# A transformer block with experts: the last 512 rows leave in blocks of 256, 128 and 128, the last stage's orders are made anew, and the first expert weights are loaded ahead of a wait

**Trace summary.** One profiled execution on the slowest core, in us unless ns is written; L12 is line 12 of the kernel. 1 busy time (PEld: TensorE's weight loads), 2 busy tenths in 40 slices (PEclk: granted clock), 3 DMA queues, 4 the chain that ended last, 5 costly groups with the idle time before them and its releaser, 6 DMA issues. The chain is left out here.

```text
span 1639.2 us, 27561 instructions
## 1 busy us (share of the span) xinstructions
PE 1420.2 (87%) x9147; PEld 711.3 (43%) x9147; DVE 1300.1 (79%) x2659; ACT 1093.7 (67%) x2253; POOL 536.3 (33%) x628
## 2 busy tenths in 40 slices
PE   3799999999999999999999999999999853999400
PEld 2455555554555443443344333433344232888300
DVE  5778888888898999999999999999999134565355
ACT  4067677677677467777777777778777731999444
POOL 6035435435435322330132402323132416000374
PEclk9589999999999899999999999999999965999855
DMA  6504232232242222213221213102210125788322
GB/s 186 157 14 133 83 102 70 75 112 61 75 117 55 74 77 68 78 51 91 71 67 54 67 52 80 55 33 69 70 46 33 59 81 165 214 256 245 103 64 71
DMA packets 108159, 148.96 MB, mean 91 GB/s; under 512 B 13525, under 2 KB 63453, under 8 KB 108017
## 3 DMA queue, kind: packets, MB, share of 16 engines
q1 hardware_dynamic: 102588, 137.99, 29.1%
q0 software_dynamic: 4096, 8.40, 1.8%
q10 hardware_dynamic: 1332, 0.81, 0.2%
HBM read 78.70 MB, written 67.13 MB: 89 GB/s over the span
## 5 line engine op out<-in xcount | busy, mean ns | idle before, releaser
L487 ACT ACTIVATE at_probs<-at_b 128x512 f32<-128x512 f32 (+3 forms) x1792 | 865.8, 558 | 377.7 <-PE at_b L424 372.9
L603 DVE TENSOR_REDUCE at_mx<-at_a 128x1 f32<-128x512 f32 (+3 forms) x1664 | 992.0, 660 | 75.0 <-PE at_a L406 40.7
L424 PE MATMUL at_b<-fq,km 64*128 64x512 f32 (+3 forms) x1792 | 668.0, 437 | 16.8 <-ACT at_probs L487 13.2
L401 PE MATMUL at_a<-km,fq 64*128 64x512 f32 (+2 forms) x1664 | 549.1, 453 | 24.5 <-DMA fq<-rest 14.8
L424 PEld LDWEIGHTS at_b<-fq,km 64*128 64x128 f32 x1792 | 295.4, 186 | 403.1 <-ACT at_probs L487 340.2
L437 PE MATMUL at_pv<-at_probs,at_vst 128*32 128x512 f32 (+3 forms) x3584 | 440.4, 564 | 0.0
L401 PEld LDWEIGHTS at_a<-km,fq 64*128 64x128 f32 x1664 | 273.7, 190 | 123.8 <-DVE at_mx L603 81.2
L763 POOL TENSOR_SCALAR_AFFINE_SELECT at_probs<-at_probs 128x512 f32<-128x512 f32 x128 | 81.3, 635 | 284.7 <-ACT at_probs L487 283.8
L1682 POOL DMA_INDIRECT t_got<-expert_out,t_out_pos x64 | 62.2, 972 | 172.7 <-issue 172.7
L437 PEld LDWEIGHTS at_pv<-at_probs,at_vst 128*32 128x32 f32 x3584 | 71.1, 108 | 103.3 <-issue 51.1
L1589 DVE TENSOR_TENSOR t_hid_lo<-t_hid,t_hid_hi 128x512 fp32r<-128x512 f32 x92 | 61.3, 687 | 62.1 <-ACT t_hid_hi L1434 62.1
(11 more groups left out here) (242 smaller groups left out, 1274.5 us busy)
## 6 DMA issues: line engine op xcount, KB each, us to landing
t_w<-w_parts SPq DMA_DIRECT2D x46, 512.0 KB, 4.5
sums<-at_osb SPq DMA_DIRECT2D x64, 256.0 KB, 2.0
fq<-query SPq DMA_DIRECT2D x128, 96.0 KB
km<-key SPq DMA_DIRECT2D x128, 96.0 KB
query<-late_q_hi SPq DMA_DIRECT2D x28, 256.0 KB, 3.1
key<-late_k_hi SPq DMA_DIRECT2D x28, 256.0 KB, 3.7
t_x_tok<-expert_rows SPq DMA_DIRECT2D x23, 256.0 KB, 4.7
expert_out<-t_y_tok SPq DMA_DIRECT2D x23, 256.0 KB, 5.1
```

Source lines behind the costliest of these rows:

```text
L401: mm = pe.matmul(scores, fq[g][rows_, qt * P:(qt + 1) * P], km[g][rows_, first:first + k, kh * HALF:kh * HALF + w], start=True, stop=not d ...
L424: pe.matmul(b_bank[k % B_BANKS][:, 0:w], km[g][rows_, j % 2, kt * P:(kt + 1) * P], fq[g][rows_, q0:q0 + w], start=True, stop=True).then_in ...
L487: act.activation(probs[t % PROBS][:, j, 0:w], b_bank[k % B_BANKS][:, 0:w], ACT.Exp).then_inc(exp_done, 1)
L603: dve.tensor_reduce(mx[:, kh, qt, heads[0]:heads[0] + k], bank_of(step)[:, 0:k * w].rearrange("p (k w) -> p k w", k=k), AX.X, ALU.max).the ...
```

**Old kernel.**

| what | value |
|---|---|
| time, median of 3 runs | 1644.31 us (1642.85 to 1645.01) |
| profiled execution: its time, its span | 1640.94 us, 1639.2 us |
| busy: TensorE, VectorE, ScalarE, GpSimd | 87%, 79%, 67%, 33% |
| mean granted clock of TensorE | 0.926 |
| gathers of "leave" (`t_got`), line 1682 | 64, 62.2 us busy, 972 ns each |
| weight loads (`t_w<-w_parts`) | 46 of 512 KB, median 4.5 us from issue to landing |

**Computes.**

```python
def _moe(x, gate_w, gate_b, W1, b1, W2, b2):
    xt = x.reshape(b * s, d)                       # 4096 rows of 128
    probs = softmax(xt @ gate_w + gate_b)          # 8 experts
    top_v, top_i = top_k(probs, 2)
    for e in range(E):
        h = gelu(xt @ W1[e] + b1[e]) @ W2[e] + b2[e]   # 128 -> 512 -> 128
        out = out + combine[:, e:e + 1] * h
# the end of the second block, and the last line of the whole:
x_in = u + _layernorm(_attention(u, ...), ln1_g, ln1_b)
ffn = x_in + _layernorm(_moe(x_in, ...), ln2_g, ln2_b)
return x + _layernorm(ffn)
```

**Modification.** The last block of 512 rows becomes three, of 256, 128 and 128 rows, so there are 10 blocks where there were 8. The steps of "leave" are sorted by new times: `LEAVE` has new numbers, the time of a block is counted from its end, and a small block's steps lie closer together. SyncE loads both weight matrices of the first two tiles as soon as the routing is known, looks up the first two row positions, and then waits for fills and scatters; before, all waits stood first, and rows and weights followed in turn.

```diff
 LEAVE = {
-    "act": {"weigh": .39, "root1": .61, "norm1": .92, "root2": 2.22, "norm2": 2.46},
-    "dve": {"mix": .61, "stats1": .76, "scale1": .98, "gain": 1.42, "add_w": 1.83, "stats2": 2.19, "scale2": 2.59,
-            "out": 3.34},
+    "act": {"weigh": 0, "root1": .4, "norm1": .49, "root2": .97, "norm2": 1.07},
+    "dve": {"mix": .15, "stats1": .27, "scale1": .45, "gain": .67, "add_w": .75, "stats2": .83, "scale2": 1.02, "out": 1.25},
     "pool": {"gather": 0},
 }
+SIZES = (HQ,) * (NBLK - 1) + (2, 1, 1)
+LEAVE_BLOCKS = tuple((sum(SIZES[:n]), size) for n, size in enumerate(SIZES))
...
+def leave_order(who):
+
+    times = []
+    for n, (first, size) in enumerate(LEAVE_BLOCKS):
+        for step, at in LEAVE.get(who, {}).items():
+            times.append(((first + size) / HQ + .1 * max(n - NBLK, 0) + at * (.7 + .3 * size / HQ), step, n))
+    return [(step, n) for _, step, n in sorted(times)]
...
-                          + [("leave",) + s for s in block_order(LEAVE, who, range(NBLK))])
+                          + [("leave",) + s for s in leave_order(who)])
...
-            sp.wait_ge(scattered, 16 * 2 * TB)
-            sp.wait_ge(spare_put, 16)
-            sp.wait_ge(fill_put, 16 * E)
-            sp.wait_ge(routed, 1)
...
-            for t in range(TILES):
-                firsts[t] = sp.value_load(route[0:1, t:t + 1], min_val=0, max_val=XS_ROWS - TILE)
+            def load_x(t):
                 after(sp, "tile", "pe", "turn_x", t - 2)
                 sp.dma_start(x_tok[t % 2][:, :, :], ...).then_inc(x_landed[t % 2], 16)
+
+            def load_w1(t):
                 experts[t] = sp.value_load(route[0:1, TILES + t:TILES + t + 1], min_val=0, max_val=E - 1)
                 after(sp, "tile", "pe", "h3", t - 2)
                 sp.dma_start(w1[t % 2][:, :, :]..., w_parts[0][...]).then_inc(w1_landed[t % 2], 16)
...
+            sp.wait_ge(routed, 1)
+            for t in range(2):
+                load_w1(t)
+                load_w2(t)
+            for t in range(2):
+                find_tile(t)
+            sp.wait_ge(spare_put, 16)
+            sp.wait_ge(fill_put, 16 * E)
+            sp.wait_ge(scattered, 16 * 2 * TB)
+            for t in range(2):
+                load_x(t)
+            for t in range(2, TILES):
+                find_tile(t)
+                load_x(t)
+                load_w1(t)
+                if t >= 3:
                     load_w2(t - 1)
...
-            for n in range(NBLK):
+            for n, (first, size) in enumerate(LEAVE_BLOCKS):
                 after(sp, "leave", "dve", "out", n)
-                sp.dma_start(out_v[:, n * HQ:(n + 1) * HQ, :], z_out[n % 2][:, :, :]).then_inc(stored[n % 2], 16)
+                sp.dma_start(out_v[:, first:first + size, :], z_out[n % 2][:, 0:size, :]).then_inc(stored[n % 2], 16)
...
                 elif step == "weigh":
-                    act.wait_ge(gathered[i], 16 * 2 * HQ * (n // 2 + 1))
+                    first, size = LEAVE_BLOCKS[n]
+                    act.wait_ge(gathered[i], 16 * 2 * sum(SIZES[i:n + 1:2]))
                     after(act, "leave", "dve", "mix", n - 2)
-                    for t in range(HQ):
+                    for t in range(size):
...
                     after(pool, "leave", "dve", "mix", n - 2)
                     passed()
-                    for t in range(HQ):
+                    first, size = LEAVE_BLOCKS[n]
+                    for t in range(size):
                         for k in range(2):
                             pool.indirect_dma_start(out=got[i][:, k, t, :], ...)
```

More of the change, by code:

```diff
@@ L1253, in tiles, with row, leaving @@
             return x[:, :].rearrange("p (t c) -> p t c", t=HQ)
-        def row(x):
-            return x[:, None, :].broadcast_to([P, HQ, D])
+        def row(x, k=HQ):
+            return x[:, None, :].broadcast_to([P, k, D])
         def block_of(x, n):
             return x[:, n * HQ:(n + 1) * HQ, :]
+        def leaving(x, n):
+            return x[:, LEAVE_BLOCKS[n][0]:sum(LEAVE_BLOCKS[n]), :]
         def tiles_in(n):
@@ L1322, in _, with find_tile @@
                              ).then_inc(w1_landed[t % 2], 16)
-                if t >= 1:
+            def find_tile(t):
+                firsts[t] = sp.value_load(route[0:1, t:t + 1], min_val=0, max_val=XS_ROWS - TILE)
+            sp.wait_ge(routed, 1)
[14 more added lines that the diff above has]
+                if t >= 3:
                     load_w2(t - 1)
@@ L1329, in _ @@
                 store_tile(t)
-            for n in range(NBLK):
+            for n, (first, size) in enumerate(LEAVE_BLOCKS):
                 after(sp, "leave", "dve", "out", n)
-                sp.dma_start(out_v[:, n * HQ:(n + 1) * HQ, :], z_out[n % 2][:, :, :]).then_inc(stored[n % 2], 16)
+                sp.dma_start(out_v[:, first:first + size, :], z_out[n % 2][:, 0:size, :]).then_inc(stored[n % 2], 16)
             for s in stored:
-                sp.wait_ge(s, 16 * NBLK // 2)
+                sp.wait_ge(s, 16 * len(LEAVE_BLOCKS) // 2)
         @block.tensor
@@ L1405, in _ @@
                     after(act, stage, "dve", at[3], n - 2)
-                    op = act.activation(at[1][i][:, :], at[0][i][:, :, 1], ACT.Sqrt, bias=eps)
+                    op = act.activation(at[1][i][:, 0:SIZES[n]], at[0][i][:, 0:SIZES[n], 1], ACT.Sqrt, bias=eps)
                 elif step == "centre":
@@ L1439, in _ @@
                 elif step == "weigh":
-                    act.wait_ge(gathered[i], 16 * 2 * HQ * (n // 2 + 1))
+                    first, size = LEAVE_BLOCKS[n]
+                    act.wait_ge(gathered[i], 16 * 2 * sum(SIZES[i:n + 1:2]))
                     after(act, "leave", "dve", "mix", n - 2)
-                    for t in range(HQ):
+                    for t in range(size):
                         op = act.activation(weighed[i][:, t, :], got[i][:, 0, t, :], ACT.Identity,
-                                            scale=weight[:, 0, n * HQ + t:n * HQ + t + 1])
+                                            scale=weight[:, 0, first + t:first + t + 1])
                 elif step == "norm1":
                     after(act, "leave", "dve", "scale1", n)
-                    for t in range(HQ):
+                    for t in range(SIZES[n]):
                         op = act.activation(z[i][:, t, :], z[i][:, t, :], ACT.Identity,
@@ L1460, in then, with layer_stats, scale_shift @@
                 chain(dve, "dve", op)
-            def layer_stats(source, st, mv):
-                for t in range(HQ):
+            def layer_stats(source, st, mv, size=HQ):
+                for t in range(size):
                     op = dve.bn_stats(st[:, t, :], source(t))
                 then(op)
-                for t in range(HQ):
+                for t in range(size):
                     op = dve.bn_aggr(mv[:, t, :], st[:, t, :])
                 return op
-            def scale_shift(rt, mv, sc, sh):
-                then(dve.reciprocal(sc[:, :], rt[:, :]))
-                return dve.scalar_tensor_tensor(sh[:, :], mv[:, :, 0], -1.0, sc[:, :], ALU.mult, ALU.mult)
+            def scale_shift(rt, mv, sc, sh, size):
+                then(dve.reciprocal(sc[:, 0:size], rt[:, 0:size]))
+                return dve.scalar_tensor_tensor(sh[:, 0:size], mv[:, 0:size, 0], -1.0, sc[:, 0:size], ALU.mult, ALU.mult)
             def route_fills():
@@ L1598, in _ @@
                     after(dve, "leave", "dve", "add_w", n - 2)
-                    for t in range(HQ):
+                    first, size = LEAVE_BLOCKS[n]
+                    for t in range(size):
                         op = dve.scalar_tensor_tensor(z[i][:, t, :], got[i][:, 1, t, :],
-                                                      weight[:, 1, n * HQ + t:n * HQ + t + 1], weighed[i][:, t, :],
+                                                      weight[:, 1, first + t:first + t + 1], weighed[i][:, t, :],
                                                       ALU.mult, ALU.add)
@@ L1606, in _ @@
                     after(dve, "leave", "dve", f"scale{k + 1}", n - 2)
-                    op = layer_stats(lambda t: (z, joined)[k][i][:, t, :], l_stats[k][i], l_mv[k][i])
+                    op = layer_stats(lambda t: (z, joined)[k][i][:, t, :], l_stats[k][i], l_mv[k][i], SIZES[n])
                 elif step in ("scale1", "scale2"):
@@ L1611, in _ @@
                     after(dve, "leave", "act", f"norm{k + 1}", n - 2)
-                    op = scale_shift(l_root[k][i], l_mv[k][i], l_scale[k][i], l_shift[k][i])
+                    op = scale_shift(l_root[k][i], l_mv[k][i], l_scale[k][i], l_shift[k][i], SIZES[n])
                 elif step == "gain":
                     after(dve, "leave", "act", "norm1", n)
-                    op = dve.tensor_tensor(z[i][:, :, :], z[i][:, :, :], row(rows["ln2_g"]), ALU.mult)
+                    k = SIZES[n]
+                    op = dve.tensor_tensor(z[i][:, 0:k, :], z[i][:, 0:k, :], row(rows["ln2_g"], k), ALU.mult)
                 elif step == "add_w":
@@ L1620, in _ @@
```

(8 more changed lines are left out.)

**Outcome.** The edit hardly moved the run time (+0.14%).

The change made the kernel slower by a little: 1646.79 us against 1643.93 us (medians of 33 runs each). The medians lie 2.9 us apart; the ratio of the times over all runs is 1.0014 with a 95% interval of 1.0009 to 1.0020, which is 2.3 us (1.5 to 3.3).

What follows compares the result with a forecast made beforehand. The prediction saw two places that matter, the start of the tile stage and the drain, with GpSimd's gathers pacing the blocks between. Gains of 0.6 + 3.5 + 0.2 = 4.3 us gave 1640.0 us, range 1637.3 to 1643.0.

Steps and rivals of the forecast that it cites:

- 3.7 at the end: Drain after the last gather: net 3.5 us gained, and perhaps 0.2 more from a smaller last store.
- The early weights: Start of the tiles: weights taken off the path buy almost nothing alone, since the rows' low part ends nearly as late.
- an unlikely way to lose: Tile start: 2 MB of early loads delay scatters and rows some 4 us; with later gathers 1645.5 us; slower: chance 0.05.
- The lookup's 0.6 us: Start of the tiles: the row load no longer waits for a lookup after the last scatter, gaining about 0.6 us.
- The drain's 3.5 us: After the last gather: an end shorter by 4.6 us, less last data landing 1.1 us later, net 3.5 us.
- a shorter end: Drain, last gather's data to last addition: 7.9 us with 128 rows instead of 12.5, a gain of 4.6 us.
- later last gathers: Last block's gathers wait for the 256-row block's mix to free their buffer; last data land 1.1 us later.
- a last store: End of the kernel: a smaller last store gives perhaps 0.2 us more.
- the blocks between: Blocks between tile start and drain: paced by GpSimd's gathers, so the new orders change little there.

**Why the prediction was wrong.**

Forecast were 1640.0 us and a gain of 4.3 us: 0.6 at the start of the expert tiles, 3.7 at the end. Measured was a loss of 2.3 us. The traces have 3.64 us lost at the start and 0.35 won at the end.

**The early weights were priced at zero cost. This is the step that failed, and it is the main cause of the outcome.** The prediction said that taking the lookup and the weights off the path at the start of the tiles buys 0.6 us. It named the 2 MB of loads falling on the last fills and scatters, and priced that at some 4 us, but as an unlikely way to lose and not as a term of its sum. They did fall there. The last scatter took 5.96 us to land instead of 2.22, while the DMA engines were 92% busy, and the first expert matmul came 3.64 us later. With the early loads alone, put into the kernel before, it took 3.8 us more (2.3 to 5.3); with them taken out of the changed kernel it was 1.3 us faster than before (0 to 2.8). With the lookups early but all weights behind the scatters it was 2.5 us faster than before (1.0 to 3.9). With one load of 512 KB early instead of four the scatter landed in 2.32 us. As the prediction itself saw, the weights had next to nothing to gain: before the change they landed at 1383.20 us, and the rows' low part (the last step of preparing the rows) was ready at 1383.17. So the move could win nothing and delayed the one transfer that everything waited for. What the Trainium skill states, "DMA: Bandwidth & Descriptors", Issuing engines are not separate DMA queues, agrees: transfers started by different engines run on the same 16 DMA engines and interleave there. GpSimd's scatter and SyncE's loads did, at 5.96 us for that scatter.

**The lookup's 0.6 us** was at the upper edge of what showed. With the lookups alone taken forward, the rows were asked for 0.5 us sooner and the first matmul started 8.03 us after the last scatter's issue, against 8.25 before and up to 8.62 in the kernels with SyncE's loads as before.

**The drain's 3.5 us did not come, and this step failed too.** (The drain is the time from the last gathers to the end.) It was put together from a shorter end (-4.6 us) and later last gathers (+1.1 us). The shorter end was well sized once the work begins: from the weigh of the last gather's data to the last addition's end it took 8.11 us, 7.9 forecast, 12.51 before. But the prediction let that work begin when the data land. It began 4.75 us after the last gather's issue, 2.62 before, behind norm2 (ScalarE's part of the second normalization) of the last whole block. So from the last gather's issue to the last addition's end only 2.27 us were won, 15.13 to 12.86. The later gathers were undersized: the last came 83.10 us after the first instead of 80.45, 2.65 us more. Net, with a last store that lands 0.73 us sooner after the last addition (0.2 forecast), 0.35 us. The term for the gathers took norm1 (the first normalization) of the last whole block at its old distance from its gathers, ending 8.79 us after the block's last gather was issued. With the new orders it ended 10.14 us after it: ScalarE does root2 of the block before ahead of weigh, and VectorE waits for norm2 and does `out`, its last addition, of the block before ahead of stats1. Each block's steps thus hang on the steps of the one before, and the last small block, however short, queues behind norm2 of the last whole block.

**Of the two terms the later gathers did not matter.** With a third buffer for the last block its gather was issued 2.84 us sooner, and the end did not move: all of it reappeared as data that lay waiting for ScalarE's order. The prediction treated the two terms as adding up; the end was set behind that order, and the gathers' delay lay in its shadow. How much a better order would win was not settled. The one try, `out` behind the next block's stats1, shortened the wait and stretched the gathers, and came to 99.71 us from the first gather to the end, where the same kernel without that move took 98.35.

**Right** was that the blocks between are paced by the gathers and change little: the first 62 of 64 gathers started within 77.35 us, 77.76 before.

**What to carry to other kernels.**

Before moving a load forward, ask which transfer will be in flight beside it: if the next stage waits for a small transfer, 2 MB ahead of it in the same DMA engines cost 3.7 us here, while one load of 512 KB, issued 2.8 us before the transfer, cost 0.1 us. And check first that the moved load ends a wait: here two inputs arrived within 0.03 us of each other, so moving one alone could win nothing.

When a last block is cut into small ones, its steps only get short if the engines' orders let them by; find the long step of the block before that stands ahead of them, since a wait that is removed in front of it is paid back there: 2.84 us were, here.

**What the runs showed of the hardware.**

A gather's issue on GpSimd is stretched by VectorE's work on two operands in SBUF: 0.94 us became 1.39 us while `out` (a 128x512 addition of two SBUF tiles, 0.66 us) began 0.08 us before it. What counts is the gather's own start. In the eight traces 60 gathers began with 0.17 to 0.63 us left of such a 128x512 addition or multiplication, and each took longer by what was left less 0.11 to 0.13 us: 0.45 us with 0.58 left, 0.08 with 0.20 left. A gather in whose middle the addition began took no longer (0.95 us). Three gathers began within 0.03 us of the operation's start: they took 0.94 to 0.95 us, and the operation took 0.73 to 0.76 us instead of 0.66 to 0.69. The sum of such stretches went from 1.93 to 3.89 us by moving `out` a little in the order, and from 1.87 to 2.87 us between the kernel before and the one with the early loads alone, whose code is the same there. That such VectorE work and GpSimd's reads of SBUF contend is stated by the Trainium skill, "SBUF — State Buffer", Who interferes with whom; the trace agrees by these coincidences; it was not tried apart from the order.

The first expert tiles took one of two lengths, whatever the change: first matmul to first gather was 157.4 to 157.5 us in four kernels and 155.9 to 156.2 us in four, and the kernel before and the one with only the blocks and orders changed, which have the same code there, fall on different sides (157.52 and 155.87). The granted clock differs in these stretches. The windows view, clock in the third column from the right, first the changed kernel, then the one with only the blocks and orders changed:

```profile
core 0: us, PE busy (x) PEld busy (x) DVE busy (x) ACT busy (x) POOL busy (x), PEclk, DMA share, GB/s
1388.00:1392.00 4.00, 2.50 (x7) 1.79 (x6) 0.69 (x1) 2.35 (x3) 4.00 (x4) 0.50 0.22 66
1392.00:1396.00 4.00, 3.11 (x12) 2.26 (x11) 1.38 (x2) 3.40 (x7) 1.99 (x2) 0.78 0.03 2
1396.00:1400.00 4.00, 2.88 (x7) 2.33 (x8) 1.89 (x3) 2.03 (x5) 0.00 (x0) 0.65 0.61 195
1400.00:1404.00 4.00, 4.00 (x19) 3.23 (x19) 1.99 (x4) 4.00 (x8) 0.00 (x0) 0.92 0.28 53
```

```profile
1388.00:1392.00 4.00, 4.00 (x11) 3.14 (x12) 0.02 (x1) 2.05 (x5) 3.59 (x3) 0.58 0.82 294
1392.00:1396.00 4.00, 1.98 (x12) 1.46 (x11) 3.22 (x5) 3.24 (x7) 0.00 (x0) 1.00 0.58 202
1396.00:1400.00 4.00, 4.00 (x21) 3.32 (x20) 1.42 (x3) 4.00 (x8) 0.00 (x0) 1.00 0.61 176
1400.00:1404.00 4.00, 4.00 (x20) 3.26 (x20) 2.10 (x4) 3.85 (x7) 0.00 (x0) 1.00 0.62 227
```

Both start at half speed (1.2 GHz, 0.50 to 0.58) after the long wait for the scatters. In the second the clock then stays at 2.4 GHz (1.00); in the first it falls back (0.65 from 1396 to 1400) after the first tile's matmuls, though an idle stretch of 2.0 us between the first two tiles is in both. That is 1.5 us of difference that no part of the change explains, and it is why a single pair of spans is a poor judge of a change of this size. Each kernel has one trace, so which length its other executions took is not known. The 3.8 us of the early loads stand clear of it; the 1.3 us by which the kernel without them beat the one before do not.
